# An attention kernel on one core: the lead-in reordered, PSUM banks dealt three and four, work moved from ScalarE to GpSimd

## What was changed

The banks for chunks become three instead of four, those for ScalarE four instead of three, and ORDER is another string with as many steps of each kind. In the lead-in the blocks go two at a time (four chunks, then two units), the units beside them start with block 0 instead of 2, the first transposition of maxima comes after block 16 instead of 18, 16 dummy matmuls are added after the transposes of V's weights, and the last three pairs of blocks have 22 dummy matmuls each. GpSimd takes from ScalarE the scaling of the W and U weights and the normalisation of the second batch element's eight tiles, and from VectorE one subtraction of the first split. VectorE's statistics of those eight tiles are issued one tile at a time instead of four at a time.

```diff
--- before.py
+++ after.py
@@ -27,8 +27,8 @@
 
 
 
-ORDER = ("SJcSScJcSScScPScccSSPSccSScPcSScScPcScScSPcSSSPcScScSPcSScScPTcSScJScScJScccc")
-FIRST_UNIT = 2
+ORDER = ("SScPcSSccSJScSccSPcSSSccPScSSccPScScJcSScScPSccSJScSSccPTcSScJccSSScPcScSPcSc")
+FIRST_UNIT = 1
 
 
 def cond_attention(nc: bass.Bass, x, cond, wq, wk, wv, ww, wu, out):
@@ -68,7 +68,7 @@
 
 
         ps = ctx.enter_context(nc.psum_tensor("ps", [P, 8, 512], F32))
-        MAX_BANKS, ST_BANK, ST_BANKS, PV_BANK = 4, 4, 3, 7
+        MAX_BANKS, ST_BANK, ST_BANKS, PV_BANK = 3, 3, 4, 7
         OPEN_BANK, SUM_BANK, IDLE_BANK, COLUMN_BANK = 4, 0, 1, 2
 
         X = sb("X", [P, NT, H], F32)
...
@@ -150,13 +147,12 @@
 
         opening = [("wt", Q), ("wt", K), ("xt", 0), ("xt", 1), ("qk", 0, Q, 0), ("qk", 0, K, 0),
                    ("wt", V), ("qk", 0, K, 1), ("qk", 0, Q, 1)]
-        FIRST_BESIDE = 2
+        FIRST_BESIDE = 0
         beside_first = [("v", 0), ("v", 1), ("sums", V)] + [("v", t) for t in range(2, TB)]
         beside_first += [("qk", 1, m, n) for m in (Q, K) for n in range(2 * C)]
-        TURN_AFTER = BLOCKS + 2
-        NORM_STEP = STEPS
-
-        rest = [("wu", i, b) for b in range(B) for i in range(2)] + [("m", b, o) for b in range(B) for o in range(HH)]
+        TURN_AFTER = BLOCKS
+
+        rest = [unit for b in range(B) for unit in [("wu", i, b) for i in range(2)] + [("m", b, o) for o in range(HH)]]
         rest += [("xt", t) for t in range(TB // 2, TB)] + [("qk", 2, m, n) for m in (Q, K) for n in range(2 * C)]
         rest += [("v", t) for t in range(TB, NT)] + [("qk", 3, m, n) for m in (Q, K) for n in range(2 * C)]
         rest += [("skip", t) for t in range(TB)] + [("att", t) for t in range(TB)]
@@ -196,7 +192,7 @@
         copy_ahead[4 * (ALL - STEPS + 1)] = PAIRS - 2
         index = {unit: n for n, unit in enumerate(banked)}
         FREED = index[("st", LAG, 0, 0)]
-        FREE_BANKS = (4, 5, 6, 3, 0, 1)
+        FREE_BANKS = (3, 4, 5, 6, 0, 1)
         LAST_BANKS = (0, 1, 3, 2)
         bank_of = [OPEN_BANK + n % 4 if n < OPEN else ST_BANK + (n - OPEN) % ST_BANKS if n < FREED else
                    FREE_BANKS[(n - FREED) % len(FREE_BANKS)] for n in range(len(banked))]
@@ -206,7 +202,6 @@
             before[n] = last_user.get(bank)
             last_user[bank] = n
         LAST_OPEN_USER = max(n for n in range(OPEN) if bank_of[n] == PV_BANK)
-        scale_ahead = {round(4 * step_of[unit]) - 8 + 2 * i: unit[1:] for i, unit in enumerate(rest[:2 * B])}
 
         def taken(eng, *unit):
 
...
@@ -443,19 +437,28 @@
                 nc.gpsimd.tensor_tensor(vs2[:].rearrange("p b a -> p (b a)"), dcoef[:, V].rearrange("p b a -> p (b a)"),
                                         s2col[:].rearrange("p b a -> p (b a)"), ALU.mult).then_inc(vs2_ready, 1)
 
-            def shift(k):
-
-                t = slice(k * TB // 2, (k + 1) * TB // 2)
+            def scale_weights(i, b):
+                if b:
+                    pool.wait_ge(bank_filled, index[("wu", i, 0)] + 1)
+                for a in range(HH):
+                    last = nc.gpsimd.tensor_scalar(Wsc[:, i, a], Wr[:, W + i, a], dcoef[:, W + i, b, a:a + 1], None, ALU.mult)
+                last.then_inc(w_scaled, 1)
+
+            def norm_apply(k):
                 pool.wait_ge(rstd_ready, k + 1)
-                nc.gpsimd.tensor_tensor(drop[:, t], mv[:, t, 0], rstd[:, t], ALU.mult).then_inc(drop_own, 1)
-                pool.wait_ge(drop_own, k - B + 1)
-                nc.gpsimd.tensor_tensor(drop[:, t], zeros[:, 0:TB // 2], drop[:, t], ALU.subtract).then_inc(drop_ready, 1)
+                for t in range(k * TB // 2, (k + 1) * TB // 2):
+                    nc.gpsimd.tensor_scalar(X[:, t], X[:, t], mv[:, t, 0:1], rstd[:, t:t + 1],
+                                            ALU.subtract, ALU.mult).then_inc(xhat_ready, 1)
 
             inverse_roots(0)
             pool.wait_ge(sums_ready, 1)
             demodulate(Q, 2, 0)
             inverse_roots(1)
             demodulate(Q, 2, 1)
+            pool.wait_ge(lo_ready, 3)
+            pool.wait_ge(hi_ready, 4)
+            last_col = slice((C - 1) * 512, C * 512)
+            nc.gpsimd.tensor_tensor(lo[:, Q, last_col], lo[:, Q, last_col], hi[:, Q, last_col], ALU.subtract).then_inc(lo_ready, 1)
             pool.wait_ge(lo_ready, 4)
             for n in range(4):
                 style(n, W + n // B, n % B)
@@ -481,7 +484,8 @@
                 nc.gpsimd.tensor_tensor(X[:, t], X[:, t], yb[:, n % 4], ALU.add).then_inc(y_added, 1)
 
             events = [(qk_step(g, m) + 1.8, "low", (g, m)) for g in range(1, G) for m in (Q, K)]
-            events += [(1.7, "roots", 2), (3.7, "roots", 3)]
+            events += [(3.3, "roots", 2), (5.3, "roots", 3)]
+            events += [(0.1 * i + (step_of[("wu", i, 0)] + 0.4 if b else 0.2), "scale", (i, b)) for b in range(B) for i in range(2)]
             events += [(spread_step(g) + 4.2, "normalise", g) for g in range(G - 1)]
             events += [(step_of[unit] + 0.9, "add", unit) for unit in rest if unit[0] in ("skip", "att")]
             for _, what, v in sorted(events, key=lambda e: e[0]):
@@ -489,7 +493,9 @@
                     split_low(*v)
                 if what == "roots":
                     inverse_roots(v)
-                    shift(v)
+                    norm_apply(v)
+                if what == "scale":
+                    scale_weights(*v)
                 if what == "normalise":
                     normalise(v)
                 if what == "add":
@@ -511,14 +517,17 @@
                     last = nc.vector.tensor_tensor(X[:, t:t + 2], X[:, t:t + 2], cb[:, 0, 0:1].to_broadcast([P, 2, H]), ALU.mult)
                 after(last)
 
+            def tile_stats(t):
+                last = nc.vector.bn_stats(stats[:, t], X[:, t])
+                if (t + 1) % (TB // 2) == 0:
+                    after(last)
+                    for i in range(t + 1 - TB // 2, t + 1):
+                        last = nc.vector.bn_aggr(mv[:, i], stats[:, i])
+                    last.then_inc(var_ready, 1)
+
             def norm_stats(k):
-                t = range(k * TB // 2, (k + 1) * TB // 2)
-                for i in t:
-                    last = nc.vector.bn_stats(stats[:, i], X[:, i])
-                after(last)
-                for i in t:
-                    last = nc.vector.bn_aggr(mv[:, i], stats[:, i])
-                last.then_inc(var_ready, 1)
+                for t in range(k * TB // 2, (k + 1) * TB // 2):
+                    tile_stats(t)
 
             def norm_apply(k, tiles):
                 dve.wait_ge(rstd_ready, k + 1)
@@ -540,6 +549,8 @@
                 col = slice(c * 512, (c + 1) * 512)
                 taken(dve, "qk", 0, m, c)
                 split_high(m, col)
+                if count == 4:
+                    return
                 dve.wait_ge(hi_ready, count)
                 nc.vector.tensor_tensor(lo[:, m, col], lo[:, m, col], hi[:, m, col], ALU.subtract).then_inc(lo_ready, 1)
 
@@ -593,7 +604,7 @@
 
             events = [(block_step(q / 2), "chunk", q) for q in range(N_CHUNKS)]
             events += [(block_step(0) + 0.1, "split", (K, 1, 3)), (block_step(2) + 0.1, "split", (Q, 1, 4))]
-            events += [(1.1, "stats", 2), (3.1, "stats", 3)]
+            events += [(0.9 + 0.5 * (t - TB), "stats", t) for t in range(TB, NT)]
             events += [(qk_step(g, m) + 0.8, "high", (g, m)) for g in range(1, G) for m in (Q, K)]
             events += [(STEPS * PG * (g + 1) - (0 if g < G - 1 else STEPS) + 3.7, "reciprocals", g) for g in range(G)]
             for _, what, v in sorted(events, key=lambda e: e[0]):
@@ -602,8 +613,8 @@
                 if what == "split":
                     split_first(*v)
                 if what == "stats":
-                    dve.wait_ge(x_styled, v - 1)
-                    norm_stats(v)
+                    dve.wait_ge(x_styled, (v - TB) // (TB // 2) + 1)
+                    tile_stats(v)
                 if what == "high":
                     g, m = v
                     taken(dve, "qk", g, m, 2 * C - 1)
@@ -657,15 +668,6 @@
                 for i, piece in enumerate(pieces):
                     act.dma_start(stack[64 * hd + i:64 * hd + HEAD_ROWS:3, 0, col],
                                   (hi, lo)[piece][hd * D:(hd + 1) * D, m, col]).then_inc(first_loaded[m][c], 16)
-
-            def scale_weights(i, b):
-                act.wait_ge(dcoef_ready, 2 * B)
-                if b:
-                    act.wait_ge(bank_filled, index[("wu", i, 0)] + 1)
-                for a in range(HH):
-                    last = nc.scalar.activation(Wsc[:, i, a], Wr[:, W + i, a], ACT.Copy,
-                                                scale=dcoef[:, W + i, b, a:a + 1])
-                last.then_inc(w_scaled, 1)
 
             def copy_output(p):
                 act.wait_ge(pv_done, STEPS * (p + 1))
@@ -731,11 +733,6 @@
```

(34 more changed lines are left out.)

## What the kernel has to compute

```python
x_in = x
x = x * s1[:, None, :]
x = (x - mean(x)) * rsqrt(var(x) + 1e-5)                 # over the channels
q = heads(einsum('bsh,oh->bso', x, q_weight) * q_dc)     # *_dc: rsqrt of weight^2 . style^2
k = heads(einsum('bsh,oh->bso', x, k_weight) * k_dc)
v_flat = einsum('bsh,oh->bso', x, v_weight) * v_dc * s2
attn = softmax(einsum('bhqd,bhkd->bhqk', q, k) * 16 ** -0.5)
out = einsum('bhqk,bhkd->bhqd', attn, heads(v_flat))     # back to [b, s, 256]
out = einsum('bsh,oh->bso', out, w_weight) * w_dc
skip = einsum('bsh,oh->bso', v_flat, u_weight) * u_dc
return x_in + out + skip
```

## Baseline

| | before |
|---|---|
| median of 3 runs | 445.77 us (445.46 to 453.82) |
| the profiled execution | 450.01 us, span 447.3 us |
| TensorE matmul busy | 425.9 us (95%) |
| VectorE busy | 359.8 us (80%) |
| ScalarE busy | 327.8 us (73%) |
| GpSimd busy | 63.0 us (14%) |
| VectorE's maxima (L570), 512 of them | 317.9 us busy |
| ScalarE's exponentials (L731), 512 of them | 271.3 us busy |

### One profiled run, no edit

The page is one execution under the profiler, slowest core; times in us unless marked ns, Lnnn a source line. Parts: engine busy times, 40 slices in busy tenths (PEclk is TensorE's granted clock), DMA queues, the critical chain, the costliest instruction groups (busy, mean ns, idle before and its releaser), DMA issues.

```text
span 447.3 us, 10813 instructions
## 1 busy us (share of the span) xinstructions
PE 425.9 (95%) x4370; PEld 220.0 (49%) x4370; DVE 359.8 (80%) x633; ACT 327.8 (73%) x664; POOL 63.0 (14%) x61
## 2 busy tenths in 40 slices
PE   6979997989999999999999999999999999998986
PEld 5735554454445444444444444444444444444445
DVE  6665699967989997998989889989898899883023
ACT  2321345899888888788888888888888888868860
POOL 5408063100000002020000020215111113000000
PEclk9995797999999999999999999999999999979999
DMA  7328917030212136317212123177030412000013
GB/s 248 108 50 297 191 25 283 0 75 12 61 28 59 31 123 179 123 68 189 56 34 54 39 56 142 51 203 153 21 66 25 112 34 80 5 12 5 18 47 106
DMA packets 21431, 38.81 MB, mean 87 GB/s; under 512 B 4970, under 2 KB 13418, under 8 KB 21382
## 3 DMA queue, kind: packets, MB, share of 16 engines
q1 hardware_dynamic: 19910, 36.69, 29.7%
q10 hardware_dynamic: 1472, 1.44, 1.2%
HBM read 19.92 MB, written 14.93 MB: 78 GB/s over the span
## 4 chain that ended last, share of the span: by engine, by line
PE 78%; DVE 7%; ACT 6%; DMA 4%; SPq 2%; issue 2%
PE ps L945 24%; PE ps L915 18%; PE ps L895 14%; PE ps L809 10%; PE ps L802 6%; DVE mx L570 5%; ACT prob L731 4%; PE ps L954 3%; SPq L321 2%; DMA Wr<-in_L_cond_q_weight_dram 2%; PE ps L819 1%; DMA denominators<-ob 1%; DMA den<-denominators 1%; PE ps L779 1%; PE ps L773 1%
## 5 line engine op out<-in xcount | busy, mean ns | idle before, releaser
L570 DVE TENSOR_REDUCE mx<-ps 128x1 f32<-128x512 f32 x512 | 317.9, 683 | 40.9 <-PE ps L915 39.5
L731 ACT ACTIVATE prob<-ps 128x512 f32<-128x512 f32 x512 | 271.3, 604 | 45.2 <-PE ps L895 41.9
L915 PE MATMUL ps<-kst,qst 48*128 48x512 f32 x512 | 173.4, 458 | 5.5 <-DVE mx L570 4.9
L895 PE MATMUL ps<-qst,kst 50*128 50x512 f32 x512 | 171.9, 446 | 2.4 <-ACT prob L731 1.2
L945 PE MATMUL ps<-prob,vv 128*32 128x256 f32 x2048 | 139.4, 390 | 2.1 <-ACT prob L731 2.1
L915 PEld LDWEIGHTS ps<-kst,qst 48*128 48x128 f32 x512 | 76.8, 190 | 65.7 <-DVE mx L570 39.4
L895 PEld LDWEIGHTS ps<-qst,kst 50*128 50x128 f32 x512 | 78.4, 187 | 38.8 <-ACT prob L731 28.6
L945 PEld LDWEIGHTS ps<-prob,vv 128*32 128x32 f32 x2048 | 54.4, 110 | 66.4 <-issue 37.6
L468 POOL TENSOR_TENSOR lo<-lo,hi 128x1024 f32<-128x1024 f32 x6 | 14.3, 2376 | 195.2 <-DVE hi L536 195.2
L701 ACT ACTIVATE lo<-ps,dcoef 128x256 f32<-128x256 f32 (+1 forms) x28 | 14.2, 506 | 13.6 <-PE ps L802 10.0
L706 ACT COPY vv<-ps 128x256 f32<-128x256 f32 x16 | 5.9, 374 | 21.5 <-PE ps L802 19.7
(11 more groups left out here) (78 smaller groups left out, 237.4 us busy)
## 6 DMA issues: line engine op xcount, KB each, us to landing
qst<-q_pieces SPq DMA_DIRECT2D x30, 192.0 KB, 3.9
kst<-k_pieces SPq DMA_DIRECT2D x30, 192.0 KB, 4.3
q_pieces<-hi SPq DMA_DIRECT2D x4, 1024.0 KB, 4.1
k_pieces<-hi SPq DMA_DIRECT2D x4, 1024.0 KB, 4.5
X<-in_x_dram SPq DMA_DIRECT2D x4, 512.0 KB, 8.3
q_pieces<-lo SPq DMA_DIRECT2D x4, 512.0 KB, 4.9
k_pieces<-lo SPq DMA_DIRECT2D x4, 512.0 KB, 6.0
X<-in_x_dram SPq DMA_DIRECT2D x2, 1024.0 KB, 7.4
```

Source lines behind the costliest of these rows:

```text
L570: nc.vector.tensor_reduce(mx[:, p % 2, 2 * r + hd:2 * r + hd + 1], ps[:, q % MAX_BANKS], AX.X, ALU.max).then_inc(chunk_taken, 1)
L731: last = nc.scalar.activation(prob[:, v % 4, c, hd], ps[:, bank], ACT.Exp, scale=SCALE)
L895: last = nc.tensor.matmul(ps[:, bank], kst[rows(hd, ROWS), p % SLOTS, s * P:(s + 1) * P].bitcast(F32R), qst[rows(hd, ROWS), p % SLOTS, c * ...
L915: nc.tensor.matmul(ps[:, q % MAX_BANKS], qst[rows(hd, HEAD_ROWS), p % SLOTS, qt * P:(qt + 1) * P].bitcast(F32R), kst[rows(hd, HEAD_ROWS), ...
```

## Forecast, written ahead of the run

The prediction took TensorE to set the loop's pace, with VectorE close behind. Gains of 6.4 + 3 + 1 less 2 us made 8.4 us, taken from 445.8 us to give 437.4 us, with 429 to 447 us for 8 times in 10.

## On the chip

Slower: a run takes 1.2% more time than it did.

| | before | after |
|---|---|---|
| median | 447.58 us (445.46 to 453.82) | 452.75 us (451.25 to 453.53) |
| profiled execution, its span | 450.01 us, 447.3 us | 453.46 us, 451.7 us |
| VectorE's maxima | L570, 317.9 us busy | L581, 322.0 us busy |
| ScalarE's exponentials | L731, 271.3 us busy | L733, 269.6 us busy |
| GpSimd busy | 63.0 us (14%) | 79.7 us (18%) |

The ratio is 1.0119, 95% interval [1.0064, 1.0175]: the changed kernel is slower by about 5 us, and 437.4 us had been forecast. Some executions of these kernels are slow as a whole, at a lower granted clock, and all ratios leave them out.

The account below looks back on a forecast made before the run.

Parts of the forecast that it names:

- whole gain of 8.4 us: Lead-in and start of the loop: 6.4 + 3 + 1 - 2 us faster, with nothing expected from the loop.
- The clock term, 6.4 us: Lead-in: about 5.2 blocks run at half clock; dummy matmuls keeping the clock up give back 1.23 us each, 6.4 us.
- The price of four chunks in a row on three banks: Lead-in: TensorE waits for VectorE inside each double block, costing an estimated 2 us in all.
- Nothing from the loop: Loop: same steps of each kind and alternating heads leave TensorE's work per pair unchanged; no gain, within a few microseconds.
- The strongest way to the slower side: Loop: three banks stall TensorE, 1 us per pair over some 15 pairs, giving 455 us; slower by over 2%: chance 0.13.
- the two heads' alternation: Loop: the new order still lets neighbouring score matmuls alternate between two heads, so TensorE's work per pair stays unchanged.
- What ScalarE gives away: Loop: work taken from ScalarE lies off the path that TensorE sets, so moving it gains nothing there.
- The 3 us that the prediction expected at the start of the loop: Start of loop: multiplication with values lasts 1.86 us, later 1.00; with maxima turned two blocks earlier, 3 us gained.
- The 1 us for statistics by single tiles: On the chain: statistics for four tiles take 1.32 us; spread out they may cost 1 us less.

## Looking back

### Why the prediction was wrong

**The outcome.** The changed kernel took 452.75 us where 437.4 us had been forecast, a ratio of 1.0119 [1.0064, 1.0175] to the kernel before. Two of the change's three parts cost and one gives back. The lead-in, from which the prediction drew its whole gain of 8.4 us, costs: added to all the rest it took the kernel from 1.0007 to 1.0119, some 5 us more, and added to GpSimd's share alone from 0.9936 to 1.0012, some 3.4 us more. The traces show two sources. On the changed kernel's three banks the double blocks (four chunks in a row) took 3.8 us longer than on four (31.1 against 27.2 us up to the first split): that is the part that the change itself is shown to bring. And in the traces of both kernels with the new lead-in and without further dummy matmuls the first chunk came 3.4 to 4.5 us later, with a late rise of TensorE's clock, which is told below. The deal (three banks for VectorE's chunks, four for ScalarE, and the order of steps that goes with it) alone measured 1.009, some 4 us more. GpSimd's share (the work moved from ScalarE, with statistics by single tiles and the units in another order) alone measured 0.9936, some 3 us less. Each of these ratios is uncertain by about 0.6%, so the signs and the sum (4 + 3.4 to 5 - 3, against 5.3 measured) are firmer than the single sizes.

**The clock term, 6.4 us, was read from one execution.** The prediction took the half clock between about 33 and 48 us as the kernel's own and counted on dummy matmuls to end it. With the lead-in unchanged and GpSimd's share alone, and in the kernel before with 28 dummy matmuls ahead of its first weights, the blocks from the first chunk to the first split of maxima (the point at which VectorE has all maxima of the first pair) took 26.2 us, where the profiled execution of before needed 31.8 us at a mean clock of 0.73. Neither kernel has the new dummy matmuls at the place that the change puts them. So the 5.6 us were there to be had without the change, in some executions. And the sum took them off the median of 445.8 us, though the execution from which they were read took 450.0 us. In the changed kernel the clock in this stretch was 0.89 instead of 0.73, higher as forecast, and the stretch was still 31.3 us.

**The price of four chunks in a row on three banks, put at 2 us in all, was mis-sized.** A double block took 3.63 us, where two single blocks at full clock take 2.98 us: on three banks its fourth chunk needs the bank of its first, and TensorE stands idle until VectorE has read that one, for 0.29 to 0.56 us in each of the eight double blocks ahead of the first split, 3.8 us in all. With both kernels started at an early rise of the clock, the changed lead-in's blocks took 31.1 us and the old ones 26.2 us; about 1 us of the 4.8 is one more unit that lies ahead of the last chunk. With double blocks on four banks they took 27.2 us, and with the old single blocks on three banks 26.3 us: it is the two together that cost. Taking the blocks singly again, alone, did not bring it back (31.4 us): the units that start two blocks earlier then fill their four banks before ScalarE, which is still issuing the transfers of the first pieces, copies the first one, and TensorE waits 3.3 us; the projection behind that wait took 2.07 us, which is half clock.

**"Nothing from the loop" hid a large cost and nearly as large a gain.** The strongest way to the slower side had named the cause: three banks too few to carry VectorE over a step of TensorE. Under the old order they are: the eleven pairs in the middle took 271.6 us instead of 250.6, and the kernel 5.6% more. The prediction put this cost at 1 us per pair with the new order; the new order leaves about 0.2 us per pair of it (22.50 to 22.55 us with the deal against 22.30 to 22.41 without, in the eight of these pairs that vary little from trace to trace). At the start of the loop, from the first to the third split, the deal added 1.7 us on top of GpSimd's share (50.7 against 49.0, both at a clock of 0.93); alone it took 56.7 against 53.7 us, but at 0.85 against 0.94, so how much of these 3.0 us is the deal's is open. In the two pairs at the end the old order took 1.3 us longer, at a mean clock of 0.92. On the old banks the new order took 258.8 us in the eleven pairs, so order and banks can't be judged apart. The prediction judged the order only by its count of steps and by the two heads' alternation, and that is not what tells them apart.

**The tail behind the last maxima was not in the sum.** The new order leaves more work when VectorE has finished. ScalarE's exponentials in the tail (us, busy us (count), granted clock, DMA share, GB/s), the kernel before and then after:

```profile
407.21:447.30 40.09, 20.42 (x41) 1.00 0.17 49
```

```profile
410.37:451.70 41.33, 21.11 (x43) 1.00 0.16 47
```

Two more exponentials keep ScalarE busy for 0.7 us more, and 16 more matmuls TensorE for 1.3 us more (35.27 against 34.00); the tail grew by 1.2 us. The deal alone has the same 43 and the same 41.3 us. It goes with the order: 41.5 us with the new order on the old banks, 39.8 us with the old order on the new ones.

**What ScalarE gives away did lie on the path.** The prediction held that it lies off the path, since TensorE sets the pace in the loop. At the start of the loop ScalarE worked off scalings (0.54 us each) and normalisations (0.61 us each) in one queue with the exponentials, and TensorE waited. With GpSimd's share alone the stretch from the first to the third split fell from 53.7 to 49.0 us, and neither stands on its chain any more. GpSimd takes twice as long for a normalisation (1.22 us), and the stretch became shorter all the same. The 3 us that the prediction expected at the start of the loop from the clock and an earlier transposition are not seen: the multiplication with values at half clock, 1.86 us, is still there after. The 1 us for statistics by single tiles was not tried by itself; it is contained in GpSimd's share.

**The rise of the clock at the start.** In the two profiled executions the changed kernel lost 4.5 us ahead of its first chunk, 3.9 of them because TensorE went from 1.2 to 2.4 GHz at about 21 us instead of 12. The Trainium skill, "TensorE: Matmul & The Clock Gate", section "What's actually happening", says that the throttled state is the default, that activity releases it, and that the point of the transition varies from run to run, by 500 ns either way. The traces agree that it varies, but not on the size: the rises at 12 and 21 us lie some 9 us apart. That the change brings the late rise was not shown: TensorE's program is the same up to there, and the traces with the old lead-in have both (first chunk at 27.5 to 28.1 us in three, at 31.7 us in one of 457.5 us, with GpSimd's share and the deal). With 28 dummy matmuls in the gaps ahead of the first weights the changed kernel's clock rose early, and its ratio was 1.0083 against 1.0017 for the kernel before with the same dummies. These intervals overlap, but executions at the same mean granted clock (0.976 and 0.977) took 449.8 and 449.9 us of span against 445.6 and 446.7. So 3 to 4 us of the slowdown stand without the late rise. The changed kernel's four executions took 449.5 to 451.7 us of span at a granted clock of 0.981 to 0.985, and four of it with these dummies 446.8 to 448.0 us at 0.984 and 0.985. A late rise in each of the four would fit this; only one of them has a trace, so how often it comes stays open.

### What to carry to other kernels

A gain that is read from a stretch at half clock should be checked against a second execution of the same kernel, since such a stretch may be that execution's and not the kernel's. Banks and the order of steps that fills them should be changed and judged together: here each alone cost 8 to 21 us in the eleven pairs in the middle of the loop, and both together about 0.2 us per pair. An engine with much idle time over the span can still hold others up where it mixes urgent with patient work in one queue: ScalarE, busy for 73% of the span, did so here, and moving the patient work to GpSimd paid, even at twice the time for each normalisation.

### What the runs showed of the hardware that was not expected

With the same program up to that point, TensorE's clock rose at 12 to 13 us in three traces and at about 21 us in three others; the first chunk came at 27.5 to 28.1 us or at 31.5 to 32.0 us accordingly. In the five traces with the 28 dummy matmuls ahead of the first weights it came at 26.9 to 29.0 us; whether the dummies ensure the early rise, five traces can't show.
